# First feed-forward product of a post-norm transformer block: float32 operands replaced by three bfloat16 parts and ternary bfloat16 weights

**Profiler page.** One profiled execution on the slowest core, in us unless ns is written; L12 is line 12 of the kernel. 1 busy time (PEld: TensorE's weight loads), 2 busy tenths in 40 slices (PEclk: granted clock), 3 DMA queues, 4 the chain that ended last, 5 costly groups with the idle time before them and its releaser, 6 DMA issues.

```text
span 204.4 us, 3698 instructions; the slowest of 8 cores (198.9 to 204.4 us)
## 1 busy us (share of the span) xinstructions
PE 165.2 (81%) x1320; PEld 91.6 (45%) x1320; DVE 148.2 (73%) x219; ACT 150.3 (74%) x122; POOL 145.4 (71%) x105
## 2 busy tenths in 40 slices
PE   7929774996869199896899697987699995998891
PEld 7707242422222022351327444531656454896790
DVE  3698899099999959999799269999952677015302
ACT  2369999919895999995989996999999931511020
POOL 6789999299986999999689959997998102001101
PEclk9965899588888856999589999999699999999998
DMA  5899817804799845000001550000167100540000
GB/s 118 208 292 346 218 19 167 128 0 103 153 198 190 184 124 135 3 2 0 3 0 38 147 138 29 0 5 2 25 118 156 40 3 20 132 156 29 0 0 26
DMA packets 16930, 18.66 MB, mean 91 GB/s; under 512 B 1584, under 2 KB 14096, under 8 KB 16912
## 3 DMA queue, kind: packets, MB, share of 16 engines
q1 hardware_dynamic: 16272, 17.85, 37.8%
q10 hardware_dynamic: 640, 0.57, 1.0%
HBM read 12.42 MB, written 5.51 MB: 88 GB/s over the span
## 4 chain that ended last, share of the span: by engine, by line
PE 33%; DVE 23%; issue 20%; DMA 6%; ACT 4%; SPq 3%; POOL 3%; DVEq 1%; POOLq 0%; ACTq 0%
PE lg_ps L946 12%; DVE ring L673 11%; PE sum_ps L1094 4%; DMA now<-features 3%; PE sum_ps L1071 3%; DMA features<-band 3%; DVE lt_ps L665 2%; POOL ring L605 2%; PE turn_ps L1071 2%; DVE now_ps L695 2%; SPq L407 2%; ACT ring L449 2%; PE now_ps L895 2%; PE turn_ps L908 1%; PE sum_ps L1038 1%
## 5 line engine op out<-in xcount | busy, mean ns | idle before, releaser
L605 POOL TENSOR_TENSOR ring<-past,now 128x896 f32<-128x896 f32 (+7 forms) x64 | 125.4, 2010 | 5.2 <-DMA past<-features 3.6
L449 ACT ACTIVATE ring<-ring,posb 128x2048 f32<-128x2048 f32 (+7 forms) x64 | 117.1, 1893 | 1.7 <-POOL ring L605 1.6
L673 DVE TENSOR_TENSOR ring<-past,now_ps 128x1152 f32<-128x1152 f32 (+7 forms) x64 | 80.3, 1275 | 10.0 <-DMA now<-features 4.7
L946 PE MATMUL lg_ps<-ring,small 128*32 128x512 f32 (+14 forms) x512 | 71.3, 666 | 10.5 <-ACT ring L449 6.7
L620 POOL TENSOR_TENSOR rstd<-ve,minus_half 128x1 f32<-128x1 f32 x8 | 4.5, 558 | 44.5 <-DVE ve L780 44.5
L946 PEld LDWEIGHTS lg_ps<-ring,small 128*32 128x32 f32 x512 | 13.5, 120 | 40.6 <-issue 17.8
L472 ACT ACTIVATE th<-lt_ps,half_bias 128x256 f32<-128x256 f32 x16 | 7.5, 466 | 15.5 <-DVE lt_ps L665 15.5
L1094 PE MATMUL sum_ps<-w,hT 128*128 128x256 f32 x48 | 11.4, 384 | 0.3 <-ACT hT L492 0.3
L665 DVE STREAM_TRANSPOSE lt_ps<-lg_ps 128x512 f32<-128x512 f32 x16 | 11.6, 722 | 0.0
L616 POOL TENSOR_TENSOR E_<-logit,mx 128x1024 f32<-128x1024 f32 (+1 forms) x4 | 7.5, 1863 | 4.5 <-DVE mx L723 4.5
L1094 PEld LDWEIGHTS sum_ps<-w,hT 128*128 128x128 f32 x48 | 8.7, 190 | 2.5 <-issue 0.8
(11 more groups left out here) (156 smaller groups left out, 218.2 us busy)
## 6 DMA issues: line engine op xcount, KB each, us to landing
band<-band_scratch SPq DMA_DIRECT2D x16, 256.0 KB, 4.0
band_scratch<-E_ SPq DMA_DIRECT2D x4, 512.0 KB, 11.5
past<-features SPq DMA_DIRECT2D x4, 512.0 KB, 11.1
band_scratch<-E_ SPq DMA_DIRECT2D x28, 64.0 KB, 3.0
w<-w1T SPq DMA_DIRECT2D x1, 1024.0 KB, 8.5
w<-w2T SPq DMA_DIRECT2D x1, 1024.0 KB, 12.3
past<-features SPq DMA_DIRECT2D x4, 256.0 KB, 6.2
now<-features SPq DMA_DIRECT2D x4, 224.0 KB, 11.6
```

The costliest lines, as they stand in the source:

```text
L449: nc.scalar.activation(v, v, ACT.Gelu, bias=posb[:, u:u + 1]).then_inc(gelu_done, 1)
L605: nc.gpsimd.tensor_tensor(to, before, at, ALU.subtract).then_inc(diff_pool, 1)
L673: nc.vector.tensor_tensor(to, before, at, ALU.subtract).then_inc(diff_dve, 1)
L946: ins = nc.tensor.matmul(lg_ps[r % 2][32 * hg:32 * hg + 32, :].rearrange("p (h t) -> p h t", h=HPG)[:, :, lo:P], wlog[:, s, :], ring[:, g ...
```

**Starting point.**

| | before |
|---|---|
| time, median of 3 runs (lowest to highest) | 204.32 us (204.12 to 205.39) |
| the profiled execution's time | 206.09 us |
| span of its slowest core (all cores) | 204.4 us (198.9 to 204.4) |
| TensorE matmul busy | 165.2 us, 81% |
| TensorE weight load busy | 91.6 us, 45% |
| VectorE busy | 148.2 us, 73% |
| ScalarE busy | 150.3 us, 74% |
| GpSimd busy | 145.4 us, 71% |
| granted TensorE clock of the slowest core | 0.888 of full |
| first product (L1071), TensorE matmul | 128 records, 273 to 490 ns each |

**Task.**

```python
x = layernorm(x + attention(x))
w_t = clip(round(W / max(mean(abs(W)), 1e-8)), -1, 1)    # ternary W1 [1024, 256], W2 [256, 1024]
h = gelu(x @ ternary(W1).T + b1, approximate=False)
out = h @ ternary(W2).T + b2
x = layernorm(x + out)
```

**Modification.** The rows' transpose is kept as three bfloat16 parts, `x1_parts`: high is the rounded value, middle is the rounded difference of the value and high, and low is the rounded rest after both. VectorE writes high, then middle, then the exact rest `x1_rest` in float32, then low. The ternary step of W1 writes to a bfloat16 tile. The first product takes all high parts for both banks, then middle and low of the first bank, then middle and low of the second. The residual product takes the three parts and a bfloat16 identity, which GpSimd makes at the start. The bank of the turned tokens counts as read when the rest has been taken.

```diff
@@ -138,7 +138,10 @@
         rden = sb("rden", P, NH)
         o_sb = sb("o_sb", P, C)
         oT_sb = sb("oT_sb", P, CC, P)
-        x1T = sb("x1T", P, CC, P)
+        x1_parts = sb("x1_parts", P, 3, CC, P, dtype=BF16)
+        x1_rest = sb("x1_rest", P, CC * P)
+        w1_signs = sb("w1_signs", P, CC, FF, dtype=BF16)
+        ident_bf = sb("ident_bf", P, P, dtype=BF16)
         hT = sb("hT", P, FC, P)
         stats = sb("stats", P, 2 * TB, 6)
         mv = sb("mv", P, 2 * TB, 2)
@@ -219,6 +222,8 @@
         stat_done, aggr_done = sem("stat_done"), sem("aggr_done")
         ve_done, rstd_done, norm_done = sem("ve_done"), sem("rstd_done"), sem("norm_done")
         xt_full, xt_evac = sem("xt_full"), sem("xt_evac")
+        x1_step, x1_mid, x1_low = sem("x1_step"), sem("x1_mid"), sem("x1_low")
+        ident_bf_made = sem("ident_bf_made")
         h_full, h_gelu = sem("h_full"), sem("h_gelu")
         f2_full = sem("f2_full")
         stored, table_set = sem("stored"), sem("table_set")
@@ -578,6 +583,7 @@
                                       ident[QUAD * n:QUAD * (n + 1), QUAD * n:QUAD * n + FC]).then_inc(pool_made, 1)
                 pool.wait_ge(pool_made, 5 + n)
             nc.gpsimd.memset(ones_bf[:], 1.0).then_inc(pool_made, 1)
+            nc.gpsimd.tensor_copy(ident_bf[:], ident[:]).then_inc(ident_bf_made, 1)
 
             pool.wait_ge(rows_in, 16)
             nc.gpsimd.tensor_copy(bias_parts[0:QUAD, :], biases[:]).then_inc(parts_made, 1)
@@ -694,7 +700,8 @@
                 wait(dve, tern_done, m)
                 nc.vector.tensor_scalar(below, v, tern[:, 8 + n:9 + n], None, ALU.is_lt).then_inc(tern_step, 1)
                 dve.wait_ge(tern_step, 5 + m)
-                nc.vector.scalar_tensor_tensor(out=v, in0=v, scalar=tern[:, 6 + n:7 + n], in1=below,
+                to = w1_signs[:].rearrange("p a b -> p (a b)")[:, part * FC * P:(part + 1) * FC * P][:, columns] if n == 0 else v
+                nc.vector.scalar_tensor_tensor(out=to, in0=v, scalar=tern[:, 6 + n:7 + n], in1=below,
                                                op0=ALU.is_gt, op1=ALU.subtract).then_inc(tern_done, 1)
 
             def values_out(n):
@@ -787,7 +794,15 @@
             def tokens_turned(b):
                 dve.wait_ge(xt_full, b + 1)
                 wait(dve, h_full, 2 * b)
-                nc.vector.tensor_copy(x1T[:].rearrange("p c t -> p (c t)"), tokens_bank(b)).then_inc(xt_evac, 1)
+                high, middle, low = (x1_parts[:, n, :, :].rearrange("p c t -> p (c t)") for n in range(3))
+                nc.vector.tensor_copy(high, tokens_bank(b)).then_inc(xt_evac, 1)
+
+                dve.wait_ge(xt_evac, b + 1)
+                nc.vector.tensor_tensor(middle, tokens_bank(b), high, ALU.subtract).then_inc(x1_mid, 1)
+                nc.vector.tensor_tensor(x1_rest[:], tokens_bank(b), high, ALU.subtract).then_inc(x1_step, 1)
+                dve.wait_ge(x1_step, b + 1)
+                dve.wait_ge(x1_mid, b + 1)
+                nc.vector.tensor_tensor(low, x1_rest[:], middle, ALU.subtract).then_inc(x1_low, 1)
 
             def displacements(b):
                 n = 2 if b else 1
@@ -1044,7 +1059,7 @@
                     pe.wait_ge(pt_act, HG // 2)
                 else:
                     pe.wait_ge(*turn_read[-1])
-                    turn_read.append((xt_evac, b + 1))
+                    turn_read.append((x1_step, b + 1))
                 for c in range(CC):
                     ins = nc.tensor.transpose(tokens_bank(b)[:, c * P:(c + 1) * P], xt[:, b, c * P:(c + 1) * P], ident[:])
                 ins.then_inc(xt_full, 1)
@@ -1063,14 +1078,19 @@
 
             def hidden(b, part):
 
-                n = part // 2
+                n = part % 2
                 pe.wait_ge(xt_evac, b + 1)
-                for f in range(2 * part, 2 * part + 2):
-                    h = hidden_bank(b, n)[:, f % 4 * P:(f % 4 + 1) * P]
-                    for c in range(CC):
-                        ins = nc.tensor.matmul(h, w1[:, c, f * P:(f + 1) * P], x1T[:, c, :], start=False,
-                                               stop=(f % 4 == 3 and c == CC - 1))
-                if part % 2:
+                if part >= 2:
+                    pe.wait_ge(x1_mid, b + 1)
+                for piece in range(1, 3) if part >= 2 else range(1):
+                    if piece == 2:
+                        pe.wait_ge(x1_low, b + 1)
+                    for f in range(4 * n, 4 * n + 4):
+                        h = hidden_bank(b, n)[:, f % 4 * P:(f % 4 + 1) * P]
+                        for c in range(CC):
+                            ins = nc.tensor.matmul(h, w1_signs[:, c, f * P:(f + 1) * P], x1_parts[:, piece, c, :], start=False,
+                                                   stop=(piece == 2 and f % 4 == 3 and c == CC - 1))
+                if part >= 2:
                     ins.then_inc(h_full, 1)
 
             def feed_bias(b):
@@ -1085,8 +1105,12 @@
             def feed_out(b, n):
                 y = feed_bank(b)[:, 0:C]
                 if n == 0:
-                    for c in range(CC):
-                        nc.tensor.matmul(feed_bank(b)[:, c * P:(c + 1) * P], x1T[:, c, :], ident[:], start=False, stop=False)
+                    pe.wait_ge(x1_low, b + 1)
+                    if b == 0:
+                        pe.wait_ge(ident_bf_made, 1)
+                    for piece in range(3):
+                        for c in range(CC):
+                            nc.tensor.matmul(feed_bank(b)[:, c * P:(c + 1) * P], x1_parts[:, piece, c, :], ident_bf[:], start=False, stop=False)
                 pe.wait_ge(h_gelu, 2 * b + n + 1)
                 if b == 0 and n == 0:
                     pe.wait_ge(tern_done, len(TERN_AT))
@@ -1161,12 +1185,12 @@
                 if (b := due(step, TOKENS_AT)) is not None:
                     turn_tokens(b)
                 for n in range(4):
-                    if n % 2 == 0 and (b := due(step, HIDDEN_BIAS_AT[n // 2])) is not None:
+                    if n < 2 and (b := due(step, HIDDEN_BIAS_AT[n])) is not None:
                         if b == 0 and n == 0:
                             pe.wait_ge(tern_done, len(TERN_AT) // 2)
                             pe.wait_ge(parts_made, 6)
                             pe.wait_ge(pool_made, 8)
-                        hidden_bias(b, n // 2)
+                        hidden_bias(b, n)
                     if (b := due(step, HIDDEN_AT[n])) is not None:
                         hidden(b, n)
                 if (b := due(step, FEED_BIAS_AT)) is not None:
```

**Effect.** The edit cost 0.77% of the run time.

The changed kernel took 207.85 us (median of 17 runs, 205.68 to 212.4) beside 205.48 us of the kernel before (17 runs, 204.12 to 206.34). The ratio is 1.0077 with a 95% interval of 1.0052 to 1.0103, so it is slower, by about 1.6 us. The ratio leaves disturbed runs out, which is why it is nearer to one than the two medians are.

A forecast was written before the change was run, and what follows sets the result against it. No single engine binds throughout: ScalarE and GpSimd nearly full to about 163 us, then a chain on TensorE's in-order queue. Terms -0.55 + 0.1 - 0.2, about -0.65 us, gave 203.7 us, range 202.3 to 205.0 us.

The forecast's parts named there:

- thought most likely: Whole kernel: chance 0.75 for within 1%, 0.16 for faster by over 1%, 0.09 for slower by over 1%.
- every term of the sum: Whole kernel: -0.55 us in the last block, +0.1 us in block 2, -0.2 us in block 1.
- Block 0's extra VectorE work lies in slack: Block 0: VectorE's added operations were claimed to lie in slack, with no term in the sum.
- Last block, 0.5 us less for the product and 0.05 us for the residual: Last block: 48 bfloat16 matmuls at 0.064 us, 3.07 us, replace 32 records, 3.58 us; residual product gains about 0.05 us.
- Block 2's product starts 0.8 us later and this stays hidden behind ScalarE's table load, a loss of 0.1 us: Block 2: second bank's bias waits for the rest; feed bias moves only from 178.33 to about 178.45 us.
- Block 1 gives 0.2 us back: Block 1: first half ran at 0.23 us a record, may give back 0.4 us, of which 0.2 counted.
- The low part is ready 1.2 us after the high part: Last block: three further VectorE operations, at most 0.42 us each, end about 1.2 us after the high part.
- The strongest way to a slower time: Block 2: table load waits for first half's products, block 2 loses 1.0 us, block 1 gains nothing; 204.8 us.

The follow-up runs named there:

- the float32 kernel: The kernel before the change, with the float32 product and residual product; 205.48 us.

**Why the prediction was wrong.**

The prediction was 203.7 us, 0.6 us under the kernel before, with a range of 202.3 to 205.0 us. The kernel became 0.77% slower, about 1.6 us. That it stayed within 1% of the kernel before, which was thought most likely, is luck: a gain that was forecast too small and a loss that was not forecast nearly cancel.

**The main cause** is TensorE's granted clock. After the change most cores ran three pieces of work at 1.2 instead of 2.4 GHz: the second product of block 0 (6 of 8 cores, none before), the first product of block 2 (6, before 2) and the projection of the last block (5, none before). Ahead of the first two TensorE has less to do than before: it idles 2.67 us instead of 1.7 us ahead of the one, and 1.09 us instead of 0.30 us ahead of the other, behind an idle time of 1.94 us that was there before. The stretches around the three cost 0.66, 0.74 and 0.78 us as means over the cores, 2.2 us against gains of 1.04 us in the last block and 0.19 us ahead of block 2. Of the 2.2 us, 0.13 us are not the clock's: on two cores at full clock the products on the last bands took up to 0.64 us longer. With 0.18 us more ahead of block 0 the means add up to 1.1 us in the one profiled execution; the 1.6 us are of the slowest core over all executions compared, and no count of falls was taken there.

The proof is by filling. With 15 discarded matmuls in the empty stretches or just ahead of them the half clock vanished from blocks 0 and 2, apart from two cores on which GpSimd held up a VectorE subtraction for 9.8 us, and the kernel took 0.9977 of the time before (interval 0.9937 to 1.0017). With the operand of that subtraction also moved to PSUM, so that it is not held up, the kernel took 0.992 (0.9886 to 0.9953); with the operand in PSUM and no discarded matmuls it took 1.0103 (1.0059 to 1.0147). In the float32 kernel the same matmuls changed nothing that can be measured (1.0014, interval 0.9981 to 1.0047); there they took the half clock away from block 2 too, but made it 0.44 us longer at full clock, 8.94 us instead of 8.50 us.

**The step that failed** is the silent one under every term of the sum: each was priced at the clock that the rows of the kernel before showed, as if a shorter product left the clock as it was. "Block 0's extra VectorE work lies in slack" fell for the same reason. VectorE did have room, but the product that ended sooner made TensorE's wait for ScalarE's GELU longer, 2.67 us on every core against 1.7 us, and on 6 cores what followed ran at half clock. On the core that ended last block 0's second product took 4.75 us from the start of its first record to the end of its last, against 4.17 us on the same core before.

Point by point:

- *Last block, 0.5 us less for the product and 0.05 us for the residual.* Right in kind, too small: the stretch from the read to the end fell from 10.31 to 9.27 us on every core. The 48 products took 2.69 us, 0.056 us each and not the estimated 0.064 us, and the 32 records before had taken 3.68 us, not 3.58 us, so the term was 0.99 us. The estimate doubled the distance of 0.032 us between float32 weight loads of 64 columns; bfloat16 matmuls of 128 columns, each with its own load, came faster than that. The Trainium skill, "TensorE: Matmul & The Clock Gate", section "Wait — 56ns, not 53.3ns?", gives 55 to 56 ns from one 128-column matmul to the next at the higher clock and 106 to 107 ns at the lower. The trace agrees with both: 0.056 us in the last block, 0.106 us in block 2.
- *Block 2's product starts 0.8 us later and this stays hidden behind ScalarE's table load, a loss of 0.1 us.* Right at full clock, where not even the 0.1 us came: on core 0 the residual product starts 4.59 us after the read of the turned tokens, before and after alike, the table load did not wait for the product, and the block took 8.44 us instead of 8.50 us. On six cores the half clock added 1.3 us or more. With the second bank's bias moved behind the high products, so that the product started sooner, full-clock cores still took 8.42 to 8.44 us, so the wait itself cost nothing.
- *Block 1 gives 0.2 us back.* The size came true, the reason did not. From block 1's read to the loop's last GELU every core took 18.81 us before and after. The first half of the product that took 3.68 us had done so on one core, the slowest, at half clock; on all others it ran at full clock already. On that core the delay showed behind the loop, in 10.89 us from the last GELU to the read of block 2 against 9.33 to 9.35 us on all cores after, a mean of 0.19 us. So the gain is a half clock that did not come on one core, and with a single profiled execution of the kernel before it is not shown that the change removed it. The low subtraction came into the chain with 2.0 us.
- *The low part is ready 1.2 us after the high part.* So it was in blocks 2 and 3. In blocks 0 and 1 it came another 1.2 and 1.6 us later, for a reason that the prediction did not look for: with both operands in SBUF the subtraction waited for GpSimd. With the exact rest, its first operand, in PSUM in these two blocks it took 0.42 us in every block, and the ratio was 1.0103, so this is not the cause of the slowdown.
- *The strongest way to a slower time* was named as the table load waiting for the product. It did not happen: the load began 2.5 us after the read of block 2's turned tokens on every core, before and after; a half clock was not among the ways that were weighed.

What stays open is the fall at the last projection. It came on 5 cores after the change, all of which had fallen in block 2 as well, and on none before. With the discarded matmuls in blocks 0 and 2 it came on one core of the changed kernel, and on one core with the rest in PSUM as well, each time one on which TensorE had waited 0.64 us or more for the last bands (a third core with such a wait did not fall), and on two cores of the float32 kernel, which had none without them. No run filled the stretch ahead of it, so it is not shown whether it follows from the earlier falls or from something else.

**What to carry to other kernels.**

On this chip a shorter product is not always a shorter stretch. Where TensorE already waits on both sides of it, ask what the engine does in the microseconds before the next burst, and look at the granted clock of every core, not of one, before and after. Where it falls, discarded matmuls in a stretch that is empty anyway can bring the saving back (from 1.0103 to 0.992 here). A product that started 0.8 us earlier brought the falls in block 2 from 6 cores to 3, with no gain in time that can be measured. Subtractions given to VectorE beside a busy GpSimd are better placed with one operand in PSUM, if there is room, as with both in SBUF they took 1.6 to 9.8 us instead of 0.42 us.

**What the runs showed of the hardware.**

The clock has two levels in all these traces, 1.00 and 0.50, and each core falls for itself: with the same 2.67 us of idle time ahead of block 0's second product, 6 cores of the changed kernel fell and 2 did not. Over all traces that were taken, of all the kernels here, 18 of 21 cores with 2.67 us of idle time there fell in block 0, and none of 39 with 0.80 to 1.73 us; on the four others GpSimd held TensorE's product up, and they fell too. The Trainium skill, "TensorE: Matmul & The Clock Gate", section "HAM oscillation — how this bites in real kernels", describes this with bursts of matmuls between waits for data, after which the next burst starts at the lower clock. The trace agrees, here with a wait for ScalarE: after 2.67 us of idle time 6 of 8 cores ran the next product at the lower clock, after 1.7 us none. The busy share alone does not tell it, as a stretch at the lower clock looks fuller, 2.00 of 2 us.

A VectorE subtraction of 256 elements with both operands in SBUF took 0.42 us while GpSimd was idle, 1.6 to 2.0 us beside it, once 3.7 us, and in four cases 9.8 us, to the end of five GpSimd instructions in a row. The Trainium skill, "SBUF — State Buffer", section "Who interferes with whom", says that a VectorE instruction with two SBUF inputs contends with a GpSimd instruction that reads SBUF, and that the shared port pair is an exclusive lock. The trace agrees, and shows that the hold can last over several GpSimd instructions: five stood in a row beside the 3.7 us too, and what decides how soon the subtraction gets in is not shown. With one operand in PSUM, in blocks 0 and 1, it took 0.42 us beside the same GpSimd instructions.

Where nothing else held block 2 up, the DMA that brings the last bands became the next limit. A row of core 1 of the kernel with discarded matmuls, with the idle time ahead of it:

```profile
180.95 0.74 PE L993 MATMUL now_ps<-ident,band 128*128 128x128 f32 x4 [0.64 <-DMA band<-band_scratch]
```

On that core TensorE waited 0.64 us for a band. In the changed kernel itself two cores at full clock, and with discarded matmuls and the rest in PSUM six of eight, took 2.2 to 3.8 us for the 16 products on the last bands instead of 2.07 us, with up to 0.97 us of idle time put down to that DMA. No run sped the bands up, so what a faster block 2 would gain with them is open.
